# Attention block on one core: the two score tiles of a step, together behind the slot's projections or one on each side of them

**Profile.** The page is one execution under the profiler, slowest core; times in us unless marked ns, Lnnn a source line. Parts: engine busy times, 40 slices in busy tenths (PEclk is TensorE's granted clock), DMA queues, the critical chain, the costliest instruction groups (busy, mean ns, idle before and its releaser), DMA issues.

```text
span 3841.1 us, 93450 instructions
## 1 busy us (share of the span) xinstructions
PE 3784.3 (99%) x37132; PEld 3084.5 (80%) x37132; DVE 2720.4 (71%) x4643; ACT 3018.9 (79%) x5141; POOL 1982.5 (52%) x1022
## 2 busy tenths in 40 slices
PE   7999999999999999999999999999999999999998
PEld 5878888888888888888888888888888888888886
DVE  6776767777676776767767677676776767767775
ACT  6887878878787787877878788787887877878786
POOL 2464644546445464454645546455454544646444
PEclk9999999999999999999999999999999999999999
DMA  3011111212102121021211211112111111111101
GB/s 94 21 54 45 56 45 26 59 40 56 48 23 67 35 56 48 21 72 29 56 48 33 66 26 54 48 40 62 26 54 48 48 54 26 53 48 43 51 23 56
DMA packets 100709, 178.26 MB, mean 46 GB/s; under 512 B 16192, under 2 KB 16192, under 8 KB 100288
## 3 DMA queue, kind: packets, MB, share of 16 engines
q1 hardware_dynamic: 100288, 172.29, 16.2%
HBM read 71.57 MB, written 33.55 MB: 27 GB/s over the span
## 4 chain that ended last, share of the span: by engine, by line
PE 90%; issue 3%; ACT 3%; POOL 2%; DVE 2%; DMA 0%; SPq 0%; ACTq 0%; DVEq 0%
PE psum L573 36%; PE psum L592 13%; PE psum L624 11%; PE psum L626 11%; PE psum L649 5%; PE psum L651 4%; PE psum L650 4%; PE psum L654 3%; PE psum L653 1%; PE psum L582 1%; POOL xT_lo L483 1%; POOL p_lo L489 1%; ACT p_hi L733 1%; PE psum L600 1%; ACT k_lo_hi L717 1%
## 5 line engine op out<-in xcount | busy, mean ns | idle before, releaser
L489 POOL TENSOR_TENSOR p_lo<-p_full,p_hi 128x1024 f16<-128x1024 f32 x768 | 1646.9, 2145 | 1727.1 <-ACT p_hi L733 1725.4
L732 ACT ACTIVATE p_full<-psum,prob_bias 128x512 f32<-128x512 f32 x2048 | 1428.2, 697 | 575.7 <-PE psum L626 565.5
L833 DVE TENSOR_REDUCE max_parts<-psum 128x1 f32<-128x512 f32 x2048 | 1372.2, 684 | 543.8 <-PE psum L592 543.6
L733 ACT ACTIVATE p_hi<-psum,prob_bias 128x512 f16<-128x512 f32 x2048 | 1425.0, 696 | 0.0
L592 PE MATMUL psum<-k_lo_hi,q_hi_hi 128*128 128x512 f32 x2048 | 857.2, 439 | 13.5 <-DMA q_hi_hi<-q_hi_hi 5.5
L624 PE MATMUL psum<-q_hi_hi,k_lo_hi 128*128 128x512 f32 x2048 | 804.4, 393 | 5.2 <-DVE q_shift L843 3.7
L626 PE MATMUL psum<-q_shift,k_shift 128*128 128x512 f32 x2048 | 802.6, 392 | 0.0
L649 PEld LDWEIGHTS psum<-v_parts,p_hi 128*128 128x128 f16 x6144 | 568.0, 98 | 278.4 <-issue 221.6
L649 PE MATMUL psum<-v_parts,p_hi 128*128 128x65 f16 x6144 | 764.8, 194 | 11.4 <-POOL p_lo L489 11.4
L650 PE MATMUL psum<-v_parts,p_hi 128*128 128x64 f16 x6144 | 756.2, 193 | 0.0
L651 PE MATMUL psum<-v_parts,p_lo 128*128 128x65 f16 x6144 | 752.7, 194 | 0.0
(11 more groups left out here) (71 smaller groups left out, 5871.3 us busy)
## 6 DMA issues: line engine op xcount, KB each, us to landing
q_hi_hi<-q_hi_hi SPq DMA_DIRECT2D x256, 128.0 KB, 2.2
k_shift<-k_lo_hi SPq DMA_DIRECT2D x256, 128.0 KB, 2.2
y_tile<-in_x SPq DMA_DIRECT2D x125, 256.0 KB, 2.7
result<-y_tile SPq DMA_DIRECT2D x125, 256.0 KB, 2.0
x_in<-in_xT SPq DMA_DIRECT2D x121, 256.0 KB, 2.9
o_heads<-in_L_conv_w_qkv SPq DMA_DIRECT2D x12, 256.0 KB, 4.2
p_full<-in_xT SPq DMA_DIRECT2D x4, 256.0 KB, 5.2
o_heads<-in_L_conv_w_out SPq DMA_DIRECT2D x4, 256.0 KB, 3.2
```

Of the source, the lines that this page charges most:

```text
L489: nc.gpsimd.tensor_tensor(p_lo[:, g % LO_SLOTS, :, :], p_full[:, g % 2, :, :], p_hi[:, g % HI_SLOTS, :, :], ALU.subtract).then_inc(p_lo_re ...
L732: nc.scalar.activation(p_full[:, g % 2, n, :], scores(g, n), ACT.Exp, scale=SCALE, bias=prob_bias[:, :])
L733: nc.scalar.activation(p_hi[:, g % HI_SLOTS, n, :], scores(g, n), ACT.Exp, scale=SCALE, bias=prob_bias[:, :]).then_inc(exp_done, 1)
L833: nc.vector.reduce_max(max_parts[:, u % 2, q_tile, k_half:k_half + 1], bank(b, w), AX.X).then_inc(done["row_max"], 1)
```

**Old kernel.**

| | before |
|---|---|
| median of three runs | 3842.76 us (3841.31 to 3845.83) |
| profiled execution, own time | 3843.17 us |
| span of the profile | 3841.1 us |
| TensorE matmul (PE) busy | 3784.3 us, 99% |
| TensorE weight load (PEld) busy | 3084.5 us, 80% |
| ScalarE (ACT) busy | 3018.9 us, 79% |
| VectorE (DVE) busy | 2720.4 us, 71% |
| GpSimd (POOL) busy | 1982.5 us, 52% |
| granted TensorE clock | 0.999 |

**Task.**

```python
x = ft.reshape(B, N, C)                          # B=16, N=1024, C=512
qkv = x @ w_qkv + b_qkv
q, k, v = jnp.split(qkv.reshape(B, N, 8, 3 * 64), 3, axis=-1)
attn = softmax(jnp.einsum('bxhd,byhd->bxyh', q, k) * 64 ** -0.5, axis=2)
res = jnp.einsum('bxyh,byhd->bxhd', attn, v).reshape(B, N, 512)
out = res @ w_out + b_out + x
```

**Modification.** In slots where the next step exists and isn't the first of its unit, the score tile 0 of step g+1 is issued before the slot's transposes and fills, and tile 1 after them. The first step of a unit keeps both tiles behind the fills. The matmuls, their operands, their banks and their waits are the same; the other engines' programs aren't touched.

```diff
+            def scores_apart(g):
+
+                return is_step(g) and g % UNIT != 0
+
-            def step_scores(g):
+            def step_scores(g, tiles):
...
-                for n in range(KEYS_PER_STEP):
+                for n in tiles:
 
                     wait(pe, exp_done, KEYS_PER_STEP * g + n + 1 - len(SCORE_BANKS))
...
                 for b in batches:
                     for w in ring_early(g - STEPS * b):
                         ring(b, w)
+                if scores_apart(g + 1):
+                    step_scores(g + 1, (0,))
                 for b in batches:
                     for w in transposes_of_slot(b, g - STEPS * b):
                         transpose(b, w)
                 for b in batches:
                     for piece in fills_of_slot(b, g - STEPS * b):
                         fill(b, *piece)
-                if is_step(g + 1):
-                    step_scores(g + 1)
+                if scores_apart(g + 1):
+                    step_scores(g + 1, (1,))
+                elif is_step(g + 1):
+                    step_scores(g + 1, (0, 1))
                 for b in batches:
                     for w in ring_late(b, g - STEPS * b):
                         ring(b, w)
```

**Predicted.** TensorE, its matmuls busy for 99% of the span, was taken to set the end; no work goes, only stalls on the softmax chain. 3842.8 us less 21 us of PV waits gives about 3822 us, range 3798 to 3844.

**After the run.** Run time stayed within half a per cent, down by 0.33%.

| | before | after |
|---|---|---|
| median | 3842.76 us (3841.31 to 3845.83, 7 runs) | 3831.26 us (3828.66 to 3832.11, 7 runs) |
| ratio of the times | | 0.9967, 95% interval 0.9957 to 0.9978 |
| span of the profile | 3841.1 us | 3830.3 us |
| a batch (64 slots), mean of 14 | 236.72 us | 235.86 us |

What follows compares the result with a forecast made beforehand.

Steps and rivals of the forecast that it cites:

- Faster, in the range 3798 to 3844: Whole kernel: 3822 us predicted; chances 0.60 for faster by over 0.2%, 0.28 for within 0.2%, 0.12 for slower.
- ScalarE gets its tile earlier and idles less: ScalarE waits 565.5 us for score tiles; much should go, paying only where TensorE in turn waits for ScalarE or p_lo.
- short slots after long ones: Where PV's stalls for p_hi and p_lo should sit, and where a tile's lead helps.
- a third of that, 21 us, is saved: PV waits 50.7 us for p_hi and 11.4 for p_lo, 62.1 together; a third, 21 us, taken as saved.
- The moved tile should wait for nothing: Score tile issued ahead of the fills: its bank was freed over a slot earlier, so no wait expected.
- Fills (projection matmuls) end 0.46 us later: Fills and transposes end two matmuls later; ScalarE takes v_parts copies in program order ahead of the next exponentials.
- The price: Slower side: half of 46 us, as much again of later bank releases, nothing saved: about 3870 us; slower has chance 0.12.
- the 46 us feared: ScalarE's 99 waits for v_parts copies, 88.9 us, were to grow by 46 us.

**Why the prediction was right in direction and range and wrong in its reason.**

**Faster, in the range 3798 to 3844: right, but by luck. 3822 us forecast, 3831.3 us measured.** The gain is 11.5 us where 21 were forecast, and most of it comes from waits that the prediction did not look at.

**The main cause.** TensorE waited for PSUM banks that VectorE was still emptying, in slots with output transposes, and the moved score tile fills that time. A batch has 64 slots and eight of them have transposes. In four (0, 4, 6 and 8) the transposes are so short (0.5 us) that the projection behind them reaches a bank too early; in slot 62 the transposes themselves do. A score tile in front gives VectorE 0.46 us more. These five slots got shorter by 0.96 us per batch, and slot 1 by 0.06 us, as VectorE frees a row-maximum bank there earlier: 1.02 us together. With the tile moved in slots with transposes alone, the kernel took 3830.2 us; with it moved everywhere else alone, 3843.0 us, as long as unchanged (3843.8 us beside them). With no tile moved, but VectorE's emptying addition issued before its row maximum, the kernel took 3837.1 us, and of the six slots just the three whose bank that addition empties (4, 6 and 8) got shorter, by 0.18 to 0.19 us each. So for these three, half of the 1.02 us, the wait for the bank is shown to be the cause from both sides. For slots 62 and 0 it rests on the trace: waits of 0.40 and 0.30 us for VectorE, once in each batch, that are gone after the change.

**ScalarE gets its tile earlier and idles less: right, and worth about 5 us.** Its wait for score tiles fell from 565.5 to 246.4 us. In the kernel with tiles moved only in slots without transposes it fell to 329.4 us, and the time didn't move, since a gain of 0.32 us per batch met a loss of 0.43 us in slot 48. With slot 46 left out of the change, which takes that loss away, the kernel is 5.1 us faster (3825.1 us) than with tiles moved ahead of transposes alone (3830.2 us). The prediction expected the gain in short slots after long ones; two thirds of it lie in four slots after empty ones. 2.4 us are shorter stalls ahead of PV, and 2.2 us shorter stalls of a row-maximum tile that needs keys which ScalarE and VectorE copy.

**PV (the matmuls with the values) waits 62 us for the probabilities p_hi and their rest p_lo, and a third of that, 21 us, is saved: the step that failed.** The 50.7 us for p_hi were hardly a stall of the matmuls. They are idle time of the weight loads ahead of PV, 177 times, 0.286 us each; the same gap ahead of PV stands in the trace 801 times more with "issue" as its end, 221.6 us, 0.277 us each. In the kernel before:

```profile
2001.38 0.39 PE L592 MATMUL psum<-k_lo_hi,q_hi_hi 128*128 128x512 f32 x1
2001.61 0.10 PEld L649 LDWEIGHTS psum<-v_parts,p_hi 128*128 128x128 f16 x1 [0.26 <-issue]
2001.61 0.20 PE L649 MATMUL psum<-v_parts,p_hi 128*128 128x65 f16 x1
```

```profile
2011.12 0.40 PE L592 MATMUL psum<-k_lo_hi,q_hi_hi 128*128 128x512 f32 x1
2011.35 0.10 PEld L649 LDWEIGHTS psum<-v_parts,p_hi 128*128 128x128 f16 x1 [0.28 <-ACT p_hi L733]
2011.35 0.20 PE L649 MATMUL psum<-v_parts,p_hi 128*128 128x65 f16 x1
```

Whether a releaser is named or not, PV's first matmul starts 0.23 us after the matmul before it here, which is the ordinary distance (0.23 or 0.24 us in 939 of 1024 steps). Counted in matmul starts, all beyond 0.23 us ahead of PV was 19.6 us in the whole kernel (0.11 us where the shift transpose precedes), and fell to 17.5 us: 2.1 us saved, not 21. After the change 70 fewer gaps were put down to p_hi (107) and 100 more to "issue" (901). That the p_hi entry itself shrank by 20.9 us, as much as the forecast gain, is a coincidence.

Of the 19.6 us, 10.7 lie in slot 50, where p_lo is late: GpSimd does input splits (`xT_lo`) between its p_lo steps. The change doesn't touch that (10.9 us after), and the 11.4 us for p_lo stayed at 11.5.

**The moved tile should wait for nothing: nearly.** Score tiles wait for their bank 35 times after the change, 13.6 us, against 4 times, 2.2 us. 8.5 us of it are in slot 48, and 3.6 us in slot 0, where they take back part of what the covered bank wait gives.

**Fills (projection matmuls) end 0.46 us later, and copies held in ScalarE's order could pass this on: the mechanism is real, its size much smaller.** The price was also added up wrongly: half of 46 us and as much again of later bank releases is 46 us, which makes about 3889 us and not 3870. The waits of the `v_parts` copies rose from 88.9 to 186.3 us, more than the 46 us feared, and cost nothing to be seen. It was another copy in the same order, the input's `xT_hi`, that made slot 48 longer, by 0.44 us per batch, some 6 us in all. With that one slot taken out of the change the kernel took 3825.1 us, and slot 48 fell from 3.99 to 3.57 us.

Per batch: -1.02 (the six slots with transposes), -0.20 (slots behind empty ones), +0.44 (slot 48), and -0.08 spread over the rest make the -0.86 us measured, 12.0 us over 14 batches. The spans differ by 10.8 us, so outside these batches the one profile of the changed kernel was 1.2 us longer than the one of before; what made it so stays open.

**What to carry to other kernels.**

When one engine is busy for 99% of the span, price a reordering by the start-to-start distances of its matmuls, slot by slot, and not by idle entries of the weight loads: in this kernel a gap that had the same length when no releaser was named cost nothing. Then look for short pieces of work in front of a claim on a rotating buffer, since these are where a filler of known length can pay (one such slot here had a second row-maximum tile in front already, and gained nothing). And when something is moved ahead, look for every other engine's in-order queue that holds a wait for what was pushed back: here one slot in 64 gave back a third of what the others had gained (0.44 of 1.30 us per batch). A time that stands still can hide two such effects, so time the slots one by one before calling a part of a change worthless.

**What was not expected of the hardware.**

The first float16 weight load of PV stands idle behind float32 matmuls nearly every time (978 of 1024 steps, mostly for 0.26 to 0.28 us), yet the matmuls keep their 0.23 us distance. And the first two 512-column float32 matmuls behind PV start 0.31 to 0.32 us apart, against 0.23 elsewhere, in slots with no wait in both kernels; the change leaves that cost where it was. It is not the change from float16 to float32 alone: behind four float32 transposes of 128 columns the first two are 0.31 to 0.32 us apart as well (slots 0, 1, 4 and 62 after the change).
